# The maximum pass of an attention kernel in row groups of 32 rows over four PSUM banks, and turned blocks through one bank

### What does this kernel compute?

```
q = (einsum('bld,ed->ble', layernorm(x), Wq) + bq).reshape(b, l1, 16, 16)
k = (einsum('bmd,ed->bme', ctx, Wk) + bk).reshape(b, l2, 16, 16)
v = (einsum('bmd,ed->bme', ctx, Wv) + bv).reshape(b, l2, 16, 16)
s = softmax(einsum('blhd,bmhd->blmh', q, k) * SCALE, axis=2)
res = einsum('blmh,bmhd->blhd', s, v) / sqrt(sum(s * s, axis=2))[..., None]
x = x + res.reshape(b, l1, -1)
x = x + experts(layernorm(x))    # 8 experts, 1024 tokens each, gelu
```

### Which lines change?

The queries of one block of 128 rows and one half of the heads were multiplied with the keys of three, three and two heads. Now there are four matmuls, each on 32 contraction rows (two heads) and 308 columns, each into a bank of its own, and one reduction over all four banks takes the eight maxima. `kbd` holds two masked copies of the keys in place of eight. The maximum pass has four banks and one place in a chunk (two places, of banks 0 to 3 and 4 to 7, before the first chunk); the second bank of MISC is now one of the four. So the first group of the pass also waits for `qlo_ready`, and the blocks turned inside a chunk go through one bank, one after the other. The pass runs in slots 2 to 8, and the turning of the maxima moves from slot 8 to slot 9.

```diff
-MAX_GROUPS = [(0, 3), (3, 3), (6, 2)]
+ROW_GROUPS = P // 32
+MAX_AT = {2: 1, 3: 1, 4: 1, 5: 2, 6: 1, 7: 1, 8: 1}
...
-        kbd = sb("kbd", [P, KD, HPT, L2], f32r, att)
+        kbd = sb("kbd", [P, KD, 2, L2], f32r, att)
...
-        MAXB, SCB, OB, MISC = bank[0:3], bank[3:5], bank[5], bank[6:8]
-        MAXB_FIRST = bank[0:4]
+        MAXB, SCB, OB, MISC = psum[:, 0:4, :], bank[4:6], bank[6], (bank[7], bank[3])
+        MAXB_NEXT = psum[:, 4:8, :]
...
-            def scores_for_maxima(first, end, banks=MAXB):
+            def scores_for_maxima(first, end, places=(MAXB,)):
                 for k in range(first, end):
-                    t, et, j, n = GROUPS[k]
+                    t, et = GROUPS[k]
                     if k == 0:
                         tally.next(qhi_ready, KD)
-                        tally.wait(kbd_ready, tally.n["kbd_ready"])
-                    filled = tally.add(max_full)
-                    tally.wait(max_free, filled - len(banks))
-                    pe.matmul(banks[k % len(banks)][:, 0:n * L2], qhi[:, et, t * P:(t + 1) * P],
-                              kbd[:, et, j:j + n, :].rearrange("p j n -> p (j n)"),
-                              start=True, stop=True).then_inc(max_full, 1)
+                        so_far(kbd_ready, qlo_ready)
+                    tally.wait(max_free, tally.n.get("max_full", 0) // ROW_GROUPS + 1 - len(places))
+                    for i in range(ROW_GROUPS):
+                        rows = slice(32 * i, 32 * i + 32)
+                        pe.matmul(places[k % len(places)][:, i, 0:2 * L2],
+                                  qhi[rows, et, t * P:(t + 1) * P],
+                                  kbd[rows, et, :, :].rearrange("p s n -> p (s n)"),
+                                  start=True, stop=True).then_inc(max_full, 1)
+                        tally.add(max_full)
...
-            def outputs_turned(t, parity):
+            def outputs_turned(t, parity, banks=1):
                 if t == 0:
                     so_far(o_copied, x2T_ready, qlo_ready)
-                elif t == 1:
+                elif t < banks:
                     so_far(negmaxT_ready, x2T_ready)
                 else:
-                    tally.wait(ot_ready, tally.n["ot_ready"] - 1)
+                    tally.wait(ot_ready, tally.n["ot_ready"] + 1 - banks)
...
+            def half_route_turned(d):
+                if d == 0:
+                    tally.next(x2n_ready)
+                    so_far(qlo_ready, logits_ready, ot_ready)
+                so_far(x2T_ready)
+                for t in range(TPC):
+                    last = pe.transpose(MISC[0][:, t * P:(t + 1) * P], x2n[:, t, d * P:(d + 1) * P],
+                                        ident)
+                last.then_inc(misc_full[0], 1)
+                tally.add(x2T_ready)
...
                     if has["route"] and slot == 3:
-                        route_turned()
+                        half_route_turned(0)
...
-                    if k is not None:
-                        scores_for_maxima(k + 1, k + 3)
+                    if groups:
+                        scores_for_maxima(k, k + 1)
...
-                    if k is not None:
-                        scores_for_maxima(k + 3, k + 4)
-                    if has["prepare"] and slot == 8:
+                    if groups > 1:
+                        scores_for_maxima(k + 1, k + groups)
+                    if has["route"] and slot == 3:
+                        half_route_turned(1)
+                    if has["prepare"] and slot == 9:
                         maxima()
...
-                for j in range(HPT):
-                    last = dve.tensor_scalar(kbd[:, :, j, :], khi[:, :, :].bitcast(f32),
-                                             cf[:, C_HEAD + j:C_HEAD + j + 1], None, ALU.mult)
+                for s in range(2):
+                    last = dve.tensor_scalar(kbd[:, :, s, :], khi[:, :, :].bitcast(f32),
+                                             cf[:, C_HALF + s:C_HALF + s + 1], None, ALU.mult)
...
+                for k in range(TPC * KD):
+                    t, et = k // KD, k % KD
+                    tally.next(max_full, ROW_GROUPS)
+                    dve.tensor_reduce(maxes[:, t, et * HPT:(et + 1) * HPT]
+                                      .rearrange("p (i s) -> p i s", s=2),
+                                      places[k % len(places)][:, :, 0:2 * L2]
+                                      .rearrange("p i (s n) -> p i s n", n=L2), AX, ALU.max)\
+                       .then_inc(max_free, 1)
```

More of the change, by code:

```diff
@@ L60 @@
 LIFT = 2.0 ** 100
-MAX_GROUPS = [(0, 3), (3, 3), (6, 2)]
+ROW_GROUPS = P // 32
+MAX_AT = {2: 1, 3: 1, 4: 1, 5: 2, 6: 1, 7: 1, 8: 1}
 C_IDENT = 0
 C_HALF = C_IDENT + P
-C_HEAD = C_HALF + 2
-C_ESC = C_HEAD + HPT
+C_ESC = C_HALF + 2
 C_SUM = C_ESC + 1
@@ L91, in constants @@
         c[:, C_HALF + s] = (p % 32) // 16 == s
-    for j in range(HPT):
-        c[:, C_HEAD + j] = p // DH == j
     c[:, C_ESC] = np.where((p // 32) % 2 == 0, SCALE, 2 * SCALE)
@@ L310, in build_kernel @@
         hot_lo = sb("hot_lo", [P, NT, P], bf16)
-        bank = [ctx.enter_context(nc.psum_tensor(f"bank{i}", [P, 512], f32)) for i in range(8)]
-        MAXB, SCB, OB, MISC = bank[0:3], bank[3:5], bank[5], bank[6:8]
-        MAXB_FIRST = bank[0:4]
+        psum = ctx.enter_context(nc.psum_tensor("psum", [P, 8, 512], f32))
+        bank = [psum[:, i, :] for i in range(8)]
+        MAXB, SCB, OB, MISC = psum[:, 0:4, :], bank[4:6], bank[6], (bank[7], bank[3])
+        MAXB_NEXT = psum[:, 4:8, :]
         HIDB = [bank[i] for i in (0, 1, 2, 5)]
@@ L420, in build_kernel @@
             xc_in[0]: 16, xc_in[1]: 16, xr_in: 32, ctx_in: 16, ln1_stats: 2, ln1_rstd: 2,
-            xn_ready: 2, xnT_ready: 4, misc_full[0]: 15, misc_full[1]: 13,
+            xn_ready: 2, xnT_ready: 4, misc_full[0]: 21, misc_full[1]: 7,
             khi_ready: 2, klo_ready: 2, kbd_ready: 1, kst_ready: 1, logits_ready: 2, logT_ready: 2,
             **{s: 16 * 6 for s in ks_in}, v_staged: 1, v_ready: 1, qhi_ready: 4, qlo_ready: 4,
-            q_stacked: 2 * 16 * 12, max_full: 48, max_free: 48, negmax_ready: 2,
+            q_stacked: 2 * 16 * 12, max_full: 64, max_free: 16, negmax_ready: 2,
             negmaxT_ready: 2, m_stacked[0]: 32, m_stacked[1]: 32, score_full: 48, exp_done: 48, sq_done: 32,
@@ L710, in outputs, with outputs_turned @@
                 act.activation(osb[:, parity, quad, :], OB[:, :], ACT.Copy).then_inc(o_copied, 1)
-            def outputs_turned(t):
-                filled = take(t % 2)
+            def outputs_turned(t, banks=1):
+                filled = take(t % banks)
                 if t == 0:
@@ L719, in outputs_turned, with route_turned @@
                                ACT.Copy).then_inc(ot_ready, 1)
-            def route_turned():
+            def route_turned(banks=1):
                 for d in range(KD):
-                    act.activation(x2T[:, d, :], take(d)[:, :], ACT.Copy).then_inc(x2T_ready, 1)
+                    act.activation(x2T[:, d, :], take(d % banks)[:, :], ACT.Copy).then_inc(x2T_ready, 1)
             def router_logits():
@@ L776, in chunk @@
                         outputs((quad + 2) % NQUAD, parity if quad >= 2 else 1 - parity)
-                    if has["prepare"] and slot == 9:
+                    if has["prepare"] and slot == 10:
                         maxima()
@@ L819, in _ @@
             for t in range(TPC):
-                outputs_turned(t)
+                outputs_turned(t, 2)
             for g in (NCH - 2, NCH - 1):
@@ L823, in _ @@
                     second_norm(t)
-                route_turned()
+                route_turned(2)
                 router_logits()
@@ L938, in queries @@
                 tally.add(qlo_ready, KD)
-            GROUPS = [(t, et, j, n) for t in range(TPC) for et in range(KD) for j, n in MAX_GROUPS]
-            def scores_for_maxima(first, end, banks=MAXB):
+            GROUPS = [(t, et) for t in range(TPC) for et in range(KD)]
+            def scores_for_maxima(first, end, places=(MAXB,)):
                 for k in range(first, end):
-                    t, et, j, n = GROUPS[k]
+                    t, et = GROUPS[k]
                     if k == 0:
                         tally.next(qhi_ready, KD)
-                        tally.wait(kbd_ready, tally.n["kbd_ready"])
-                    filled = tally.add(max_full)
-                    tally.wait(max_free, filled - len(banks))
-                    pe.matmul(banks[k % len(banks)][:, 0:n * L2], qhi[:, et, t * P:(t + 1) * P],
-                              kbd[:, et, j:j + n, :].rearrange("p j n -> p (j n)"),
-                              start=True, stop=True).then_inc(max_full, 1)
+                        so_far(kbd_ready, qlo_ready)
[7 more added lines that the diff above has]
+                        tally.add(max_full)
             def maxima():
@@ L998, in weighted @@
                     tally.add(o_copied)
-            def outputs_turned(t, parity):
```

(40 more changed lines are left out.)

### What did one profiled run look like?

The page is one execution under the profiler, slowest core; times in us unless marked ns, Lnnn a source line. Parts: engine busy times, 40 slices in busy tenths (PEclk is TensorE's granted clock), DMA queues, the critical chain, the costliest instruction groups (busy, mean ns, idle before and its releaser), DMA issues.

```text
span 798.6 us, 13820 instructions
## 1 busy us (share of the span) xinstructions
PE 698.4 (87%) x4446; PEld 500.8 (63%) x4446; DVE 579.8 (73%) x1281; ACT 374.7 (47%) x722; POOL 401.0 (50%) x435
## 2 busy tenths in 40 slices
PE   5689999899989989421199999999999999999996
PEld 3344445445444533210179979799797988979886
DVE  4856887878877868478478595886959769597662
ACT  3267587676758666452053261532515235152330
POOL 1045585657657575120615718367282662827415
PEclk9689999999999999655599999999999999999999
DMA  8552464457244460410103615335143452424304
GB/s 219 129 148 80 110 175 107 128 129 214 79 123 111 123 204 1 137 55 0 52 2 110 108 40 106 76 112 105 61 84 72 112 104 75 72 70 118 46 8 47
DMA packets 58693, 76.88 MB, mean 96 GB/s; under 512 B 7168, under 2 KB 46080, under 8 KB 58624
## 3 DMA queue, kind: packets, MB, share of 16 engines
q1 hardware_dynamic: 46368, 59.64, 27.4%
q0 software_dynamic: 12288, 16.79, 12.4%
HBM read 38.12 MB, written 16.78 MB: 69 GB/s over the span
## 4 chain that ended last, share of the span: by engine, by line
PE 75%; DVE 13%; issue 4%; POOL 4%; ACT 2%; DMA 1%; SPq 0%; DVEq 0%; POOLq 0%; ACTq 0%
PE bank L1203 23%; PE bank L1187 23%; PE bank L951 5%; PE bank L970 5%; PE bank L984 3%; PE bank L988 3%; PE bank L935 3%; PE bank L993 2%; DVE copies L1481 2%; PE bank L922 2%; DVE maxes L1307 2%; PE bank L1170 2%; PE bank L1008 1%; POOL res L1714 1%; DVE kst L1273 1%
## 5 line engine op out<-in xcount | busy, mean ns | idle before, releaser
L1203 PE MATMUL bank<-w2s,hid 128*128 128x256 f32 x1536 | 193.2, 285 | 3.9 <-issue 3.9
L1203 PEld LDWEIGHTS bank<-w2s,hid 128*128 128x128 f32 x1536 | 186.5, 192 | 7.2 <-issue 6.8
L1187 PE MATMUL bank<-xt,w1s 128*128 128x512 f32 x768 | 188.3, 400 | 0.0
L1705 POOL TENSOR_TENSOR sq<-ex 128x512 f32<-128x512 f32 x128 | 138.6, 1099 | 89.8 <-ACT ex L705 89.5
L1187 PEld LDWEIGHTS bank<-xt,w1s 128*128 128x128 f32 x768 | 142.2, 189 | 31.9
L872 ACT ACTIVATE hact<-bank,b1c 128x512 f32<-128x512 f32 x128 | 88.1, 689 | 107.4 <-DVE hid L1640 54.6
L1307 DVE TENSOR_REDUCE maxes<-bank 128x3 f32<-128x462 f32 (+1 forms) x192 | 102.0, 580 | 26.3 <-PE bank L951 25.8
L1783 POOL TENSOR_TENSOR carrier<-carrier 128x1 f32<-128x1 f32 x72 | 35.9, 498 | 160.0 <-DVE tok_next L1601 118.3
L1803 POOL DMA_INDIRECT out_dram<-y,tok_now x64 | 100.0, 1562 | 13.8 <-issue 11.2
L1640 DVE TENSOR_TENSOR hid<-hact,hid 128x512 fp32r<-128x512 f32 x128 | 94.6, 739 | 1.2
L863 ACT ACTIVATE xt<-bank 128x512 fp32r<-128x512 f32 x32 | 19.2, 598 | 153.2 <-PE bank L1170 153.2
(11 more groups left out here) (180 smaller groups left out, 883.4 us busy)
## 6 DMA issues: line engine op xcount, KB each, us to landing
qs<-qhi SPq DMA_DIRECT2D x64, 128.0 KB, 2.5
w1raw<-w_dram SPq DMA_DIRECT2D x8, 1024.0 KB, 8.2
w2raw<-w_dram SPq DMA_DIRECT2D x8, 1024.0 KB, 5.5
ks<-kst SPq DMA_DIRECT2D x96, 48.0 KB, 1.9
xc<-x_dram SPq DMA_DIRECT2D x8, 512.0 KB, 3.8
qs<-qlo SPq DMA_DIRECT2D x32, 128.0 KB, 2.5
xr<-x_dram SPq DMA_DIRECT2D x8, 512.0 KB, 5.4
out_dram<-x SPq DMA_DIRECT2D x8, 512.0 KB, 5.8
```

Source lines behind the costliest of these rows:

```text
L1187: last = pe.matmul(HIDB[k % 4][:, :], w1s[a][:, at:at + P], xt[b][:, d, h * CT:(h + 1) * CT], start=(i == 0 and d == 0), stop=(i == 2 and ...
L1203: last = pe.matmul(YB[n % 2][:, 0:D], hid[a][:, m, n * P:(n + 1) * P], w2s[b][:, m * D:(m + 1) * D], start=(m == 0 and i == 0), stop=(m == ...
L1705: pool.tensor_tensor(sq[:, (quad % 2) * 4 + 2 * i + part, :], e, e, ALU.mult)\
```

### How long did it take before?

| | us |
|---|---|
| median of 3 runs | 800.64 (799.77 to 801.3) |
| the profiled execution | 800.44 |
| its span in the trace | 798.6 |
| PE busy | 698.4 |
| DVE busy | 579.8 |
| L951 matmuls of the maximum pass, busy | 71.5 (192 of them) |
| L1307 maxima on VectorE, busy | 102.0 (192 of them) |

### Did it help?

The kernel now needs 3.1% more time.

The kernel with the change took 824.82 us (median of 4 runs, 824.23 to 826.16), and the kernel before 800.2 us on the same chip: 1.0311 times as long, 95% interval 1.0291 to 1.0331. It is slower by 3.1%, where 790 us was forecast. The experts begin 24.6 us later (their first matmul at 426.1 us instead of 401.5) and take the same time, so the whole loss lies ahead of them.

The account below looks back on a forecast made before the run. The attention's chain of waits was taken to alternate between VectorE (about 22 us of a batch) and TensorE (42). Savings of 10 + 5 + 2 + 1 less 8 gave 10 us saved: 790 us, range 778 to 800.

Parts of the forecast that it names:

- 8 us against the gains: Costs set against the savings: 1 us in each of four batches and about 0.5 in each of eight chunks for the rest.
- the later start of VectorE's chain: Last group in slot 8, behind the scores, with a long reduction: VectorE starts some 1 us later in each batch.
- the wait for the low part of the queries (`qlo`): At the start of the maximum pass, the first group waits for the low queries, 0.5 us.
- the two groups of slot 5 in one place: In the maximum pass, the two groups of slot 5 share one place, costing 0.5 us a pass.
- the single bank for turned blocks: The single MISC bank holds ScalarE's next exponentials a little in slot 4; no size of its own.
- the slower kernel that the prediction named (806 us): Row groups don't overlap, single bank and place stall TensorE and ScalarE 2 us a chunk: 806 us; slower given 0.12.
- Row groups overlap: On TensorE, four matmuls on 32 rows take 0.4 us a group, between 0.56 in a row and 0.14 side by side.
- VectorE's savings: Six of eight masked copies go, 1.75 us a batch; reductions before the first chunk fall from 11.82 to about 10.8 us.
- about 10 us from the matmuls of the pass: On TensorE, a pass falls from 4.6 to 3.2 us, 1.4 saved, about 10 us over seven passes.

### Why was the prediction wrong?

**The main cause.** The forecast was 790 us, the time 824.8, and the kernel before took 800.2. Two causes make the loss of 24.6 us, about half each, and both are matters of when VectorE does a thing, more than of how long the changed operations last. The first was not in the prediction's sum at all; the second was, at too small a size.

- *The values behind a reduction that comes a slot later: 13.4 us.* The values of a batch are written by VectorE in the middle of the maximum pass, now behind the second of eight reductions, which can't begin before slot 3; a matmul of slot 3 reads them. TensorE stood still three times, 11.5 us in all, up to 4.4 us at a time. With the values moved to behind the first reduction and nothing else changed the kernel took 811.4 us; the kernel before, with only its values moved from behind the fourth to behind the seventh of 24 reductions, took 812.2 us instead of 799.8.
- *The slots of the pass, and its one place: 12.3 us.* With the four matmuls of a group taken as two pairs, two places of two banks in turn, the values early and all groups in slots 2 to 7, the kernel took 799.1 us. With the same pairs in the slots of the change (twice as many in slot 5, the last in slot 8) it took 810.1 us, 1.0115 times the kernel before on its chip. So the slots cost 9.4 us. The other 2.7, hardly clear of the noise, are the one place against two places with pairs, two things that no run parts.

With both causes out of the way the kernel still took 799 us and not 790: the gain that the prediction counted on did not come either (see below).

**The step that failed.** The prediction set 8 us against the gains, for the later start of VectorE's chain, the wait for the low part of the queries (`qlo`), the two groups of slot 5 in one place, and the single bank for turned blocks. The step of the diff that turned `k == 4`, four reductions of 24, into `k == 1`, two of eight, was not in it, so the wait of TensorE for the values stood at nothing: it measured 11.5 us, and taking most of it away gave 13.4 us back. That omission failed first: the prediction read how long the changed operations last and not which other work stands between them. Behind it the terms that were in the 8 us were too small: the slots and the one place together measured 12.3 us. The 8 us also held less than its own parts, since 0.5 us for the low queries and 0.5 us for slot 5 in each pass were entered together as 0.5. Of the slower kernel that the prediction named (806 us), the part that row groups don't overlap did not happen; the other part, that the single place stalls TensorE, did, by about 1.2 us a pass.

**The clock.** A gap can cost more than its length. After the wait of 4.36 us that ended at 121.79 us, these are the windows of the changed kernel (the clock is the third number from the end, 1.00 is 2.4 GHz and 0.50 is 1.2 GHz):

```profile
116.00:119.00 3.00, 1.43 (x10) 0.80 (x10) 1.97 (x3) 2.24 (x5) 2.76 (x7) 1.00 1.00 309
119.00:122.00 3.00, 0.21 (x4) 0.23 (x8) 2.54 (x4) 0.00 (x0) 2.11 (x2) 0.75 1.09 314
122.00:126.00 4.00, 4.00 (x17) 1.79 (x10) 0.00 (x0) 1.19 (x3) 0.00 (x0) 0.50 1.09 236
126.00:130.00 4.00, 4.00 (x29) 1.81 (x31) 1.64 (x2) 2.17 (x5) 1.67 (x2) 0.84 0.69 196
```

and these of the kernel with the values first, where the gap at this place was 0.75 us:

```profile
119.00:122.00 3.00, 2.78 (x22) 1.34 (x21) 1.13 (x1) 1.42 (x3) 2.79 (x4) 1.00 1.10 310
122.00:126.00 4.00, 3.67 (x30) 1.31 (x30) 2.63 (x2) 2.26 (x6) 2.08 (x2) 1.00 1.08 229
```

The eight weighted matmuls behind the gap took 1.94 us at half clock and 1.07 without it. Over the stretch from 60 us to the last turning of maxima the same matmuls were busy 212.9 us with the late values and 205.7 with the early ones: of the 15.5 us that the early values gave back there, 8.3 were waits and 7.2 were clock. The Trainium skill (TensorE: Matmul & The Clock Gate, "Why this matters for your kernels") warns of a lower clock after pauses of TensorE in the middle of a kernel. The windows above agree. The prediction had priced no gap by the clock.

Not all of the 7.2 us belongs to the gaps that went. Both kernels have two waits of 3.7 us for the low queries. In the 8 us behind them, taken as two windows of 4 us (from 160 us, and again from 240 us), the changed kernel was granted 0.50 and 0.89, then 0.50 and 0.65; the kernel with the values first (from 155 and from 230 us) 0.57 and 1.00, both times. By these figures some 2.4 us of TensorE's time at full speed lie there, behind waits of the same length; this is an estimate, (1 - clock) times 4 us, summed and subtracted. So the length of a wait alone does not say how long the clock stays low behind it.

**The later end of the pass.** The prediction took 1 us a batch for a later start of VectorE's chain (rescaling, residual, keys, next queries). The chain itself did become shorter, as forecast: from the maxima of the even chunk to the end of the next low queries 21.7 us before (130.71 to 152.40) and 19.2 after (140.46 to 159.69). But it started later: 17.7 us behind the first group of the pass before (113.06 to 130.71), 20.2 with the values first (115.26 to 135.46), 19.6 with the pairs in the slots of the change (113.55 to 133.15), and 17.4 with the pairs in slots 2 to 7 (115.37 to 132.75). So what the shorter chain saved was given back at its head: the term of 1 us measured about 2.5. The wait of TensorE for the low queries was put at 0.5 us once a pass. It was 8.4 us in the stretch, in four waits of up to 3.7, where the kernel before had two waits of 2.6 us at the same place and the pairs in slots 2 to 7 two of 1.8. Behind the two long ones the clock was low too: the first eight weighted matmuls took 1.86 us there (from 160.55 us).

That the end of the pass alone makes all of the 9.4 us is not shown: the same edit took the doubled slot away, and the wait for the values, 2.7 us, went with it. One group in each of the slots 2 to 9, with the values first and so with the latest end of all, was 0.7% faster (806.9 us) than with the doubled slot, and paid at its end with 5.4 us of waits for the DMA copies that carry the maxima to the next scores. Both matter.

**The doubled slot.** Two groups in slot 5 in one place were put at 0.5 us a pass. The chain of the changed kernel shows what they did:

```profile
129.33 0.45 PE psum L951 x3
129.81 1.45 DVE maxes L1321
131.30 0.52 PE psum L951 x4
131.85 1.45 DVE maxes L1321
133.34 0.41 PE psum L951 x3
133.75 1.00 PE psum L986 x8
```

TensorE has 1.00 us of weighted matmuls to do beside the first reduction of 1.45 us and 0.67 us of scores beside the second, so it waits twice: about 8 us over the stretch (7.9 in 13 waits), 1.2 us a pass. This term was too small by more than half.

**What was right.**

- *Row groups overlap.* Four matmuls on 32 rows, 0.37 us or more each, lie in 0.41 us together, and their four weight loads of 0.18 us in 0.19. Where TensorE neither waits nor runs at half clock, the group holds 0.34 to 0.45 us of the chain; 0.4 was taken. The matmuls of the pass keep TensorE busy 29.0 us instead of 71.5. The Trainium skill's page TensorE: Matmul & The Clock Gate ("Packing small matmuls — row/col tiling") states that matmuls on different row groups run at the same time; this trace agrees (four of 0.37 us or more in 0.41).
- *VectorE's savings.* The masked copies 1.79 us less a batch (1.75 forecast), the reductions before the first chunk 0.94 us less (1 forecast).
- *The single bank* for turned blocks costs 2.3 us (0.29%) by itself, in the kernel before; that fits in the 4 us that the prediction took for it and two other terms.

**What stays open: the size of the gain.** The prediction counted on about 10 us from the matmuls of the pass over the whole kernel. In the stretch, at the same mean clock of 0.98, TensorE was busy 5.2 us less with the values first than before (205.7 against 210.9), and 3.4 us less with the pairs in slots 2 to 7 (207.5, at 0.99), which ended even with the kernel before. Part of that is the shape of the pairs: a pair by itself holds 0.34 us of the chain, as much as two pairs one behind the other or a group of four, so a slot with three pairs pays it twice. Groups of four with the gaps gone were not reached by any run, so whether they would be faster than the kernel before is not shown.

### What carries over to other kernels?

When many small steps of an engine are merged into few, look for all that is placed by counting them: work slipped in "after the k-th step" moves (here it cost 13.4 us), and if a matmul of the same slot reads it, the merged step stands in front of that matmul. A buffer of one place makes producer and consumer take turns, so its fillings must lie at least as far apart as the consumer takes to empty it, and the last of them sets when the consumer's next chain begins. Price a gap of TensorE of some microseconds at more than its length, since the clock behind it can be lower: here 8.8 us less of waits for the values (11.5 to 2.7) made the kernel 13.4 us faster, and in the kernel before 8.0 us of new waits made it 12 us slower.

### What did the runs show of the hardware?

- Weight loads on different row groups overlap too: four of 0.18 us each were done in 0.19 us.
- Behind a gap of 4.36 us the granted clock was 0.50 from 122 to 126 us and 0.84 on average from 126 to 130; behind a gap of 0.75 us it stayed at 1.00. The kernel before already has a lower clock behind its waits of 2.6 us: 0.63 from 153 to 157 us.
- Behind waits of the same length, 3.7 us, the clock came back at different times: in one kernel it was 0.50 and then 0.65 on average over two windows of 4 us, in another 0.57 and then 1.00.
- The three operations that write the values took 0.90 us from start to end in the kernel before and 2.63 us in the changed one, where a squaring of exponentials on GpSimd ran beside them. One `vrem` of 26x128 took up to 1.12 us instead of 0.28. No run tests the cause.
- One reduction over 308 columns in each of four banks took 1.44 us. Before the first chunk 24 reductions of one bank each took 11.82 us and 8 of four banks 10.88, for the same 8 x 1232 columns: merging three into one saved 8%.
- Two matmuls on row groups of their own held 0.34 us of the chain and four 0.34 to 0.45: between other matmuls the cost of such a group hardly depends on how many rows it fills.
